# Dummy products on a tile of ones, and variance's product ahead of beta's, in the prologue of GroupNorm, attention and a non-local block

## What was changed

The tile of ones grows from 64 to 128 columns, and a semaphore says when it is filled; it is the first thing GpSimd fills, and stays so. Dummy products use it for both operands and no longer wait for the group matrix and the identity. Thirteen stand where ten stood, two more wait for the statistics of the first 128 channels, two stand behind the group product, two in the middle of beta's products, three behind beta. Variance's product now stands ahead of beta's.

```diff
+AWAIT = {90: 1}
+AMID_BETA = 2
 PROLOGUE = [
-    ('stats', 0), ('warm', (0, 10)), ('stats', 1), ('bnvar', 0), ('gmean', 0), ('normlo', (0, 0)), ('norm', (0, 0)),
-    ('gain', 0), ('beta', 0), ('gvar', 0), ('whi', 'k'), ('whi', 'q'), ('norm', (0, 1)), ('k', (0, 0)), ('wlo', 'k'),
+    ('stats', 0), ('warm', (0, 13)), ('stats', 1), ('bnvar', 0), ('warm', (90, 2)), ('gmean', 0), ('warm', (11, 2)), ('normlo', (0, 0)), ('norm', (0, 0)),
+    ('gain', 0), ('gvar', 0), ('beta', 0), ('warm', (12, 3)), ('whi', 'k'), ('whi', 'q'), ('norm', (0, 1)), ('k', (0, 0)), ('wlo', 'k'),
-        ones = sb("ones", [P, HC])
+        ones = sb("ones", [P, P])
-            nc.gpsimd.memset(ones[:], 1.0)
+            nc.gpsimd.memset(ones[:], 1.0).then_inc(ones_ready, 1)
+            def dummies(count):
+                for _ in range(count):
+                    nc.tensor.matmul(ps[:, ACC, 0:P], ones[:], ones[:], start=True, stop=True)
                 if t["kind"] == "warm":
-                    pe.wait_ge(consts_ready, 1)
-                    for _ in range(t["arg"][1]):
-                        nc.tensor.matmul(ps[:, ACC, 0:P], group[:], ident[:], start=True, stop=True)
+                    name, count = t["arg"]
+                    pe.wait_ge(ones_ready, 1)
+                    if name in AWAIT:
+                        pe.wait_ge(channel_stats, AWAIT[name])
+                    dummies(count)
                 elif kind == "beta":
                     for k in range(CC if arg else 2 * CC):
                         ...
+                        if not arg and k == CC - 1:
+                            dummies(AMID_BETA)
```

More of the change, by code:

```diff
@@ L327, in program @@
         consts_ready, pool_order, dve_order = sem("consts_ready"), sem("pool_order"), sem("dve_order")
+        ones_ready = sem("ones_ready")
         channel_stats, channel_dev = sem("channel_stats"), sem("channel_dev")
@@ L1079, in take @@
                     for h in range(2):
-                        last = nc.tensor.matmul(w[half(h), :], ones[:], esum[:, arg % 2, cols(h)], start=True,
+                        last = nc.tensor.matmul(w[half(h), :], ones[:, 0:HC], esum[:, arg % 2, cols(h)], start=True,
                                                 stop=not end)
@@ L1084, in take @@
                         for h in range(2):
-                            last = nc.tensor.matmul(w[half(h), :], ones[:],
+                            last = nc.tensor.matmul(w[half(h), :], ones[:, 0:HC],
                                                     ex[:, (steps_of(UNITS) - 1) % EXP_BUFS, cols(h)], start=False,
```

## The program it belongs to

```
x = L0(x)   # (2, 256, 32, 32): GroupNorm of 32 groups, q, k, v by 1x1 convolutions,
            # attention of 4 heads over 1024 places, 1x1 convolution, + x
x = L1(x)   # non-local block: f = theta^T phi (max-pooled), softmax, y, 1x1, BatchNorm, + x

def group_norm(x, scale, bias):
    mean, var = ...                      # over 8 channels x 1024 places
    return (x - mean) * rsqrt(var + 1e-6) * scale + bias
q, k, v = (conv1x1(group_norm(x), w, b) for w, b in ...)
```

## The kernel as it stood

| what | before |
|---|---|
| median of 3 runs | 269.38 us (268.82 to 269.96) |
| profiled execution | 268.31 us, span 266.6 us |
| TensorE busy | 255.2 us, 96% of the span |
| x's last part of batch 0's statistics read by VectorE | starts at 6.84 us |
| first product of the loop (L1150) | 38.43 us |
| step from product to product of k and q, from 13.53 us on | 0.43 us |
| the same from 17.25 us on | 0.23 us |

### Its profile

The page is one execution under the profiler, slowest core; times in us unless marked ns, Lnnn a source line. Parts: engine busy times, 40 slices in busy tenths (PEclk is TensorE's granted clock), DMA queues, the critical chain, the costliest instruction groups (busy, mean ns, idle before and its releaser), DMA issues.

```text
span 266.6 us, 3647 instructions
## 1 busy us (share of the span) xinstructions
PE 255.2 (96%) x1178; PEld 162.9 (61%) x1178; DVE 177.7 (67%) x304; ACT 145.2 (54%) x225; POOL 177.0 (66%) x102
## 2 busy tenths in 40 slices
PE   5599899999999999999999999999999999989995
PEld 5587676655673847486646456666655675646861
DVE  3788979776973984658928685994861260477934
ACT  2452555566494864346717186343745786843562
POOL 8300736781899988736958989999889999630000
PEclk9779999999999999999999999999999999999999
DMA  6809921310001050000004010000000000000314
GB/s 206 307 9 214 211 56 28 79 41 0 2 1 39 1 121 0 0 0 4 0 0 118 2 40 1 0 2 1 0 2 1 0 2 0 0 1 1 120 39 159
DMA packets 6163, 12.07 MB, mean 45 GB/s; under 512 B 1089, under 2 KB 1281, under 8 KB 6145
## 3 DMA queue, kind: packets, MB, share of 16 engines
q1 hardware_dynamic: 6000, 11.83, 16.2%
q10 hardware_dynamic: 144, 0.01, 0.0%
HBM read 3.42 MB, written 2.10 MB: 21 GB/s over the span
## 4 chain that ended last, share of the span: by engine, by line
PE 90%; DVE 4%; DMA 2%; issue 1%; ACT 1%; SPq 0%; ACTq 0%; DVEq 0%
PE ps L1166 22%; PE ps L1150 12%; PE ps L1151 11%; PE ps L1069 11%; PE ps L991 8%; PE ps L993 7%; PE ps L992 7%; DVE mx L875 3%; PE ps L1080 3%; PE ps L1133 3%; PE ps L1127 3%; DMA xs<-x 2%; PE ps L1121 1%; PE ps L1023 1%; DVE khl L867 1%
## 5 line engine op out<-in xcount | busy, mean ns | idle before, releaser
L538 POOL TENSOR_TENSOR esum<-esum,ex 128x1024 f32<-128x1024 f32 x47 | 112.2, 2387 | 13.2 <-ACT ex L747 9.3
L875 DVE TENSOR_REDUCE mx<-ps 128x1 f32<-128x512 f32 x128 | 83.0, 681 | 33.6 <-PE ps L1069 32.0
L747 ACT ACTIVATE ex<-ps 128x1024 f32<-128x1024 f32 x64 | 65.1, 1025 | 54.5 <-PE ps L1151 53.9
L1166 PE MATMUL ps<-ex,vt 128*64 128x512 f32 x256 | 59.2, 599 | 0.0
L1150 PE MATMUL ps<-qhh,khl 128*128 128x512 f32 x128 | 51.9, 405 | 0.0
L1151 PE MATMUL ps<-q,k 128*128 128x512 f32 x128 | 50.3, 393 | 0.0
L1069 PE MATMUL ps<-khl,qhh 128*128 128x512 f32 x112 | 42.9, 408 | 0.2 <-DVE khl L867 0.2
L1166 PEld LDWEIGHTS ps<-ex,vt 128*64 128x64 f32 x256 | 16.9, 136 | 32.6 <-issue 30.9
L890 DVE RECIPROCAL rden<-rden 128x128 f32<-128x128 f32 x32 | 28.8, 929 | 4.6 <-ACT rden L666 4.3
L1150 PEld LDWEIGHTS ps<-qhh,khl 128*128 128x128 f32 x128 | 24.1, 188 | 12.5 <-issue 6.5
L538 POOL TENSOR_TENSOR esum<-ex 128x1024 f32<-128x1024 f32 x8 | 19.1, 2392 | 17.9 <-ACT ex L747 17.9
(11 more groups left out here) (148 smaller groups left out, 374.1 us busy)
## 6 DMA issues: line engine op xcount, KB each, us to landing
qhh<-qhh SPq DMA_DIRECT2D x20, 128.0 KB, 2.4
xs<-x SPq DMA_DIRECT2D x8, 256.0 KB, 5.3
k<-khl SPq DMA_DIRECT2D x8, 256.0 KB, 3.8
out<-xs SPq DMA_DIRECT2D x8, 256.0 KB, 2.1
khl<-khl SPq DMA_DIRECT2D x4, 256.0 KB, 4.8
wraw<-w_all SPq DMA_DIRECT2D x1, 640.0 KB, 7.3
wraw<-w_all SPq DMA_DIRECT2D x1, 512.0 KB, 5.6
q<-qhh SPq DMA_DIRECT2D x4, 128.0 KB, 3.4
```

The source lines that it names most:

```text
L538: nc.gpsimd.tensor_tensor(e, a, ex[:, g % EXP_BUFS, :], ALU.add).then_inc(summed, 1)
L747: nc.scalar.activation(ex[:, g % EXP_BUFS, :], flat[:, cols(g % 2, 2 * HALF)], ACT.Exp, scale=SCALE).then_inc(exp_done, 1)
L875: nc.vector.tensor_reduce(mx[:, u % 2, j, n:n + 1], w, axis=AX.X, op=ALU.max).then_inc(freed["dve"], 1)
L1166: last = nc.tensor.matmul(ps[half(h), ACC, :], vt[:, p // 2, t, c:c + HC], ex[:, g % EXP_BUFS, cols(h)], start=(t == 0), stop=(t == TILES ...
```

## Forecast, written ahead of the run

It took one prologue chain, then TensorE's loop (96% busy), as the bound. About 2.0 us from full-clock k and q, against k starting 0.9 us later and VectorE's 0.8 us delay, was put at 0.45 us net: 268.9 us, range 267.8 to 269.9.

## Measured

New time over old: 0.9964, so close to no change.

The changed kernel takes 268.82 us (median of 20 executions, 267.48 to 269.59), the kernel before 269.49 us in the same session (268.16 to 271.01). The ratio is 0.9964, with a 95% interval of 0.9947 to 0.9982: a small gain, clear of noise. The profiled execution after took 268.65 us, with a span of 266.9 us. It isn't shorter than the profiled one of before (268.31 and 266.6 us), so two traces alone can't show the gain.

What follows compares the result with a forecast made beforehand.

Steps and rivals of the forecast that it cites:

- the chain through beta, variance's product and the split of the weights: Prologue: one chain from x's last transfer through beta to k's first product sets its end; an earlier loop start shows whole.
- the move gains little on gain itself: Prologue: variance's product runs at 9.2 instead of 10.3, but gain comes only about 0.2 us earlier, the reciprocal standing behind hl.
- every dummy costs 0.43 us: TensorE's start: thirteen dummies take 5.6 us; with two more they end by 7.5 to 7.9, before the group product at 7.92.
- beta would end at 12.4 and k start 0.9 us late: Prologue: beta with two dummies ends at 12.4; three more hold TensorE to 13.7, so k starts 0.9 us later.
- k and q would run at full clock: Prologue's end: ten products step at 0.23 us instead of 0.43, about 2.0 us; k ends at 15.1, q at 17.1.
- The way to the other side: Prologue: clock falls despite dummies, k keeps 0.43 us steps and starts 0.9 us later: 270.3 us; slower by over 0.5%: 0.07.
- the net gain is 0.45 us: Whole kernel: full-clock k and q outweigh k's later start, for 268.9 us; within 0.5% given 0.75.

## Afterwards

### Why the prediction was right in its number and wrong about the clock

**Main cause.** The gain of 0.36% is a change in how long TensorE stays at half clock in the prologue, from execution to execution, and not a shorter chain at equal clock. The executions fall into groups by their mean granted clock. Of 70 executions of the kernel before, 30 stood in two groups with medians of 270.45 us (a mean of 0.998 to 1.0; the one profile with such a mean, with variance's product moved alone, was at half clock to 18.5 us, which its record misses) and 270.75 us (0.979 to 0.981), with long stretches at half clock; of 32 after the change, one did. In exchange 11 of the 32 stood at a mean clock of 0.991 to 0.994, with a median of 267.67 us; of the 70, none. In the group that both share, at 0.985 to 0.987, the medians are 269.03 and 268.98 us: no gain. The means of all these executions are 269.64 and 268.66 us; the difference of 0.98 us is 0.36%, the measured gain.

**What half clock costs, and where.** In all eight profiles it is 228.1 to 228.2 us from the loop's first product to the end of the span, so they differ only ahead of the loop. There the longer times come from beta. Two profiles with beta in its old place, one of the kernel before and one with the early dummies alone, had the weights equally late, with beta's start at 9.24 and 9.26 us. At half clock beta took 3.21 us, k started at 14.96 and the span was 269.1 us; at full clock beta took 1.95 us, k started at 13.50 and the span was 267.7. That is 1.4 us between the two, with eleven products of k and q at half clock in both. The shorter times near 0.992 come from k and q: in the one such profile, of the old order with all dummies, k started at 13.44 us, but the clock fell only near 13.7 and about eight of the twelve products ran at half clock; the loop began at 38.71 us, against 39.48 in the profile in which k started at 13.50. The landing of the weights spreads the times within a group: at a mean clock of 0.986 and 0.987, beta's start at 8.32 in one profile and at 9.26 in another went with spans of 266.6 and 267.7 us.

**What each part does.** With the product of variance moved alone the kernel took 268.64 us and at equal clock 0.5 us less than before: it runs while beta waits for its weights, for which TensorE was seen to wait until 8.75 to 9.26 us, instead of behind beta. With the early dummies kept, k's first product came at 13.50 us with the old order and weights at 9.26, and at 12.51 with the move; against the first profile of before, with weights at 8.32, the move brought only 0.25 us (12.76). The middle dummies (two behind the group product, two within beta, three behind beta) then cost 0.4 to 0.5 us at equal clock, since they stretch beta, VectorE adds beta's bias before it splits the weights, and k waits for the split. So at equal clock the two cancel. The early dummies on the tile of ones gain nothing alone (269.46 us), but none of 68 executions with them had the mean near 1.0 that goes with half clock from the start, against 13 of 82 without. Executions at 0.991 to 0.994 were 13 of 44 with the middle dummies, and 1 of 24 with the early ones only. Without the middle dummies the kernel took 268.56 us, the same gain within the noise (ratio 0.9968, 0.9943 to 0.9994): what they win in clock they give back in delay.

**Step by step.**
- That the chain through beta, variance's product and the split of the weights sets the start of the loop, and that the move gains little on gain itself, as the reciprocal stands behind hl (the low part of the activations) on VectorE: held. The reciprocal came at 10.53 instead of 11.12, and 0.27 us of that lay in the group product, which was earlier in this execution.
- That every dummy costs 0.43 us: right for the early ones alone. That is the price at half clock, at which they ran to near 7.1 us, and the fifteen ended at 7.55 without delaying the group product, as forecast. At full clock a dummy takes about 0.22 us.
- That beta would end at 12.4 and k start 0.9 us late, at 13.7: not one time but a range. In the first profile after the change beta began at 8.96 instead of 9.6, 0.27 us of that again from the group product; the clock fell in its midst, it ended near 11.9, and k started at 13.09, 0.33 us late. In the second the weights came at 9.15, beta ended near 12.6 and k started at 13.72, as forecast. The forecast had no term for the landing of the weights, nor for beta at half clock.
- That k and q would run at full clock: failed, and this is the step on which the forecast gain stood. In the first profile after the change the clock fell near 10.5, in the midst of beta and dummies, and the first nine of the twelve products of k and q still ran at half clock, in steps of 0.43 us; in the second seven did. Even in the one profile at 0.992, of the old order with all dummies, it fell near 13.7 and about eight of the twelve ran at half clock. The way to the other side that the prediction named, a clock that falls in spite of the dummies, is what happened; its time, 270.3 us, was too long, as in the first profile k was only 0.33 us late, and before was not one time but several.
- That the net gain is 0.45 us, 268.9 us in all: the measured 268.82 is close, and by luck: the products that were to pay for the delay stayed at half clock, and the gain came from a shift between groups of executions that the forecast did not know of. It took the one profiled execution of before for the kernel; at a span of 266.6 us it was among its quicker ones.

The Trainium skill's page "TensorE: Matmul & The Clock Gate", in its Part 1, says that the default state is throttled and that activity releases it, and that the moment differs between runs of one kernel. The traces agree: with the fifteen early dummies the first ones step at 0.22 us a record and the later ones at 0.11, and though all of these runs begin with the same products, the change came near 4.2 us in one, near 4.7 in another and near 7.1 in the first profile after. In two profiles of the kernel before, the clock that had fallen rose again near 17.0 and near 19.9.

What stays open: why one kernel falls into one group in one execution and into another in the next, and whether the middle dummies or the moved product removed more of the executions at 0.979 to 0.981 (1 of 32 with both, 2 of 12 with either beside the early dummies, 6 of 12 with neither). Counts of 1, 2 and 2 don't tell the two parts apart. The price of half clock in beta rests on single profiles, as each experiment left one.

### What to carry to other kernels

Where TensorE's clock changes in the stretch that is being tuned, one profile is one draw: take the granted clock of many executions, group by it, and compare groups at equal clock and their shares apart. Dummy products that keep the clock are free only where nothing waits behind them; here those in the idle start cost nothing, and those around beta gave their gain back. A small product that needs no load belongs ahead of one that waits for a load, in a queue that is worked in order.

### What the runs showed of the hardware that was not expected

- The granted clock in the records reads 1.00 until the first change that they hold. With variance's product moved alone, one execution read 1.00 from 10 to 18 us while k's products stepped at 0.42 us; the first profile after the change read 1.00 up to 10 us while its dummies ran at half clock to near 7.1. The Trainium skill's page "TensorE: Matmul & The Clock Gate", under "Seeing it yourself", warns that the trace's clock events have been unreliable. Here the step of equal products told the clock, 0.43 us against 0.23 for 512 columns.
- A TensorE that the profile shows as busy did not hold the clock: it was busy for all of 10 to 12 us in the first profile after the change, with products of one column and dummies between them, and the clock fell near 10.5. With the old order and the same dummies it held in one execution to near 13.7.
- Beta's sixteen records, products of one column with a load of weights each, took 1.95 us at full clock and 3.55 us at half clock.
